# Expert weight loads split and moved behind the exponentials, with two smaller reorderings at the start and at the routing

**Profile.** The page is one execution under the profiler, slowest core; times in us unless marked ns, Lnnn a source line. Parts: engine busy times, 40 slices in busy tenths (PEclk is TensorE's granted clock), DMA queues, the critical chain, the costliest instruction groups (busy, mean ns, idle before and its releaser), DMA issues.

```text
span 313.4 us, 9489 instructions
## 1 busy us (share of the span) xinstructions
PE 247.3 (79%) x3619; PEld 204.0 (65%) x3619; DVE 189.5 (60%) x442; ACT 104.0 (33%) x375; POOL 147.9 (47%) x280
## 2 busy tenths in 40 slices
PE   0986869998699699879494322599999999999961
PEld 0765758787678688758384211487787877877830
DVE  2575547777367476846715374567777777777431
ACT  1113414355133525425233100084444444444400
POOL 2156286972867386588734205302444444443111
PEclk9999978999679979999987555599999999999977
DMA  7911947679394865821224102300111111110000
GB/s 206 227 59 32 328 109 281 196 224 325 118 310 147 285 234 175 315 90 47 64 68 162 39 21 66 107 2 5 53 51 54 50 48 54 56 47 17 30 4 0
DMA packets 14532, 36.87 MB, mean 118 GB/s; under 512 B 2708, under 2 KB 8295, under 8 KB 12312
## 3 DMA queue, kind: packets, MB, share of 16 engines
q10 hardware_dynamic: 2736, 17.88, 16.1%
q1 hardware_dynamic: 10088, 13.69, 15.1%
q0 software_dynamic: 1664, 4.71, 5.0%
HBM read 31.21 MB, written 5.52 MB: 117 GB/s over the span
## 4 chain that ended last, share of the span: by engine, by line
PE 53%; issue 16%; POOL 13%; DVE 10%; DMA 3%; SPq 2%; POOLq 1%; ACT 0%; DVEq 0%
PE ps L909 16%; PE ps L923 15%; PE ps L809 5%; POOL kblk L435 4%; DMA bv_sb<-in_bv 3%; PE ps L720 3%; PE ps L742 3%; PE ps L776 2%; DVE xn L1044 2%; PE ps L736 2%; POOL rstd L408 2%; PE ps L895 2%; PE ps L791 1%; POOL row_rstd L423 1%; PE ps L830 1%
## 5 line engine op out<-in xcount | busy, mean ns | idle before, releaser
L684 ACT ACTIVATE hidT<-ps,cur 128x64 f32<-128x64 f32 x208 | 45.5, 330 | 71.4 <-PE ps L909 70.0
L909 PEld LDWEIGHTS ps<-zT,w_cur 128*64 128x64 f32 x1664 | 52.1, 141 | 2.8 <-issue 1.2
L923 PE MATMUL ps<-w_sb,hidT 128*64 x208 | 51.1, 392 | 2.4 <-DVE w_cur L1225 2.4
L909 PE MATMUL ps<-zT,w_cur 128*64 128x64 f32 x1664 | 52.4, 225 | 0.7 <-issue 0.3
L926 PE MATMUL ps<-w_cur,hidT 128*64 128x256 f32 x208 | 51.1, 392 | 0.0
L533 POOL COPY cur<-cols_sb 128x12 f32 x26 | 14.4, 565 | 53.5 <-DVE yout L1259 32.8
L923 PEld LDWEIGHTS ps<-w_sb,hidT 128*64 128x64 f32 x208 | 27.3, 140 | 16.6 <-issue 6.1
L1216 DVE COPY w_cur<-w_sb 128x2048 f32 x26 | 31.8, 1224 | 6.3 <-PE ps L909 4.6
L720 PE MATMUL ps<-tokw,xT 128*114 128x256 f32 x132 | 32.9, 401 | 1.3 <-DVE z L973 1.3
L435 POOL TENSOR_TENSOR kblk<-kT,head_in_half 128x152 f32<-128x152 f32 x66 | 27.6, 454 | 10.1 <-ACT kT L578 10.1
L809 PE MATMUL ps<-vblk,probT 114*64 114x51 f32 (+3 forms) x528 | 21.4, 234 | 12.1 <-issue 8.4
(11 more groups left out here) (124 smaller groups left out, 413.1 us busy)
## 6 DMA issues: line engine op xcount, KB each, us to landing
w_sb<-in_w ACTq DMA_DIRECT2D x16, 1024.0 KB, 7.6
xin<-in_x SPq DMA_DIRECT2D x32, 108.0 KB
vstack<-value_rows SPq DMA_DIRECT2D x33, 96.0 KB
token_rows<-rowbuf SPq DMA_DIRECT2D x10, 231.6 KB
value_rows<-values SPq DMA_DIRECT2D x11, 114.0 KB
b_sb<-in_expert_b SPq DMA_DIRECT2D x1, 1024.0 KB, 6.2
tokw_in<-in_tok_w ACTq DMA_DIRECT2D x1, 768.0 KB, 4.2
vstack<-value_rows SPq DMA_DIRECT2D x33, 18.0 KB
```

The lines of the kernel that those rows point to most:

```text
L684: nc.scalar.activation(hidT[:, t % 2, k, w * WIN:(w + 1) * WIN], p_hid[w][:, k * WIN:(k + 1) * WIN], ACT.Relu, bias=cur[:, t % RING, w, 2 ...
L909: ins = nc.tensor.matmul(p_hid[w][lo:lo + WIN, m * WIN:(m + 1) * WIN], w1_cur[:, w, k, m * P + lo:m * P + lo + WIN], zT[:, t % 2, k, w * W ...
L923: nc.tensor.matmul(p_down[t % 2][0:WIN, :], hidT[:, t % 2, k, 0:WIN], w2_sb[:, bass.ds(e, 1), k, :].rearrange("p e n -> p (e n)"), start=k ...
```

**Old kernel.**

| what | value |
|---|---|
| median of 3 runs (lowest to highest) | 317.1 us (313.34 to 323.04) |
| profiled execution: time, span | 315.18 us, 313.4 us |
| mean granted TensorE clock | 0.895 |
| TensorE matmul busy | 247.3 us (79%) |
| VectorE busy | 189.5 us (60%) |
| GpSimd busy | 147.9 us (47%) |
| ScalarE busy | 104.0 us (33%) |
| DMA, mean over the span | 118 GB/s |

**Computes.**

```python
x = layernorm(patches, ln1_g, ln1_b)             # 32 x 36 rows of 768
x = layernorm(x @ W + bias, ln2_g, ln2_b) + pe   # 256 wide
h = concat([cls_tok, cls_token + cls_pos, x])    # 38 rows an image
q, k, v = split(layernorm(h) @ Wqkv.T + b)       # 16 heads of 16
h = h + softmax(causal(q @ k.T / 4)) @ v
x = layernorm(h)
aff = x @ centroids.T; e = argmax(aff); alpha = sigmoid(aff[e])
hid = relu((layernorm(x) * ln_g[e] + ln_b[e]) @ w1[e].T + b1[e])   # 1024 wide
h = h + x + alpha * (hid @ w2[e].T + b2[e])
```

**Change tried.** Three things are reordered; no arithmetic changes. (1) A weight load is now one 1 MB block instead of two. One is issued after the exponentials of each of the first ten tiles, and the last six go out together behind the loop's last turn, ahead of the last tile's `prob_out`. (2) In the set-up, the column means of the embedding weights come ahead of the first patch transposes on TensorE, their input and the first statistics ahead of the table's copies on VectorE, and the scaling of the query bias, which waits for all attention weights, goes behind the first `h_norm`. (3) On GpSimd the first gathers of the expert stage alternate with the copies of expert columns, and on VectorE both first-layer copies come ahead of the first `z_out`.

```diff
             pool.wait_ge(s_route, 1)
-            for t in range(ROWS_RING):
-                gather(t)
-
+            gather(0)
...
             pool.wait_ge(s_expert, 1)
             for t in range(RING):
                 columns(t)
+                gather(t + 1)
+            for t in range(RING + 1, ROWS_RING):
+                gather(t)
...
-            def load_expert(e):
-                act.dma_start(w1_sb[:, e, :, :].rearrange("p c n -> p (c n)"),
-                              w1[e * P:(e + 1) * P, :]).then_inc(s_w, 16)
-                act.dma_start(w2_sb[:, e, :, :].rearrange("p c n -> p (c n)"),
-                              w2[e * P:(e + 1) * P, :]).then_inc(s_w, 16)
+            def load_expert(n):
+                e = n % EXPERTS
+                to, source = (w1_sb, w1) if n < EXPERTS else (w2_sb, w2)
+                act.dma_start(to[:, e, :, :].rearrange("p c n -> p (c n)"),
+                              source[e * P:(e + 1) * P, :]).then_inc(s_w, 16)
...
-                if t < EXPERTS:
-                    load_expert(t)
                 exps(t)
                 if t + 1 < TILES:
+                    load_expert(t)
+                if t + 1 < TILES:
                     h_out(t + 1)
                 if t > 0:
                     zn_row(t - 1)
                     xn_out(t - 1)
+            for n in range(TILES - 1, 2 * EXPERTS):
+                load_expert(n)
             prob_out(TILES - 1)
...
-            pe.wait_ge(s_set, SETS)
-            x_turn(0)
             pe.wait_ge(s_lnmean, 1)
             for k in range(KX):
                 ins = nc.tensor.matmul(p_mean, ln1_mean[:, k:k + 1].to_broadcast([P, P]), tokw_in[:, k, :],
...
+            pe.wait_ge(s_table, 16)
+            x_turn(0)
...
+            pe.wait_ge(s_set, SETS)
             embed(0)
...
+            dve.wait_ge(s_embed_w, 16 * 2)
+            nc.vector.tensor_scalar(ln1_mean[:, :], ln1[:, 0, :], 1.0 / PATCH_DIM, None, ALU.mult).then_inc(s_lnmean, 1)
+            x_moments(0)
             dve.wait_ge(s_table, 16)
...
-            dve.wait_ge(s_attn_w, 16 * 4)
-            nc.vector.tensor_scalar(bqk_sb[:, 0:KD], bqk_sb[:, 0:KD], float(HEAD_DIM) ** -0.5, None, ALU.mult)\
-                .then_inc(s_bq, 1)
             dve.wait_ge(s_shift, 1)
             dve.wait_ge(s_const, 1)
             z_moments(0)
             h_moments(0)
             h_norm(0)
+            dve.wait_ge(s_attn_w, 16 * 4)
+            nc.vector.tensor_scalar(bqk_sb[:, 0:KD], bqk_sb[:, 0:KD], float(HEAD_DIM) ** -0.5, None, ALU.mult)\
+                .then_inc(s_bq, 1)
...
             first_weights(0, 0)
+            first_weights(0, 1)
             z_out(0)
-            first_weights(0, 1)
             second_weights(0)
```

More of the change, by code:

```diff
@@ L661, in _ @@
                     x_out(t + 2)
-                if t < EXPERTS:
+                exps(t)
+                if t + 1 < TILES:
                     load_expert(t)
-                exps(t)
                 if t + 1 < TILES:
@@ L1076, in _ @@
             dve.wait_ge(s_set, SETS)
-            dve.wait_ge(s_embed_w, 16 * 2)
-            nc.vector.tensor_scalar(ln1_mean[:, :], ln1[:, 0, :], 1.0 / PATCH_DIM, None, ALU.mult).then_inc(s_lnmean, 1)
-            x_moments(0)
             dve.wait_ge(s_colmean, 1)
```

**Predicted.** It took the attention loop to be bound by the values' round trip through device memory, sharing DMA engines with weight blocks. Minus 12 (loop), minus 2 (set-up), minus 2 (routing) and plus 2 (issues) gave minus 14: 303 us, between 296 and 312.

**Effect.** Run time went down by 4.8%.

The changed kernel took 300.1 us (median of 4, 297.65 to 303.29), where the kernel before took 317.2 us (median of 4, 313.34 to 323.04). The ratio is 0.952, with a 95% interval of 0.946 to 0.958; ratios with an interval go by the executions within 1.5% of the fastest of their kernel, and the two medians alone give 0.946. Executions of one kernel lie up to 10 us apart here. Two traces of the changed kernel suggest a reason: the one shown here has one long wait for the values and took 297.65 us, the one of experiment 5 has two and took 304.05 us.

What follows compares the result with a forecast made beforehand.

Steps and rivals of the forecast that it cites:

- The loop: Attention loop: half the weight data per tile, started behind the exponentials, removes about half of GpSimd's 25.3 us waits: minus 12 us.
- Half of the reason: Attention loop: half as much weight data moves in a tile; part of the minus 12 us, with no size of its own.
- the other half of the reason: Attention loop: weight loads start behind the exponentials, when the values have mostly landed; part of the minus 12 us.
- The price of a wait: Attention loop: about half of GpSimd's 25.3 us of waits for the values goes, counted as minus 12 us of time.
- The set-up: Set-up: weight means start earlier and the first z no longer stands behind the query bias: minus 2 us.
- The routing: Routing: VectorE's 5.0 us wait for the expert columns shortens, and the second gather becomes the limit: minus 2 us.
- The six issues: Behind the loop: six load issues of some 0.4 us each on ScalarE precede the last tile's transposed probabilities: plus 2 us.
- The way to the slower side: Behind the loop: last six blocks delay row stores, gathers and first expert weights; with another loop limit, about 320 us.
- The other limit that was named: Attention loop: GpSimd's and VectorE's chain becomes the limit, so little is won; part of the case of about 320 us.

Runs made afterwards that it cites:

- experiment 5: The changed kernel run again with nothing altered, on another chip: 304.5 us against 318.6 us for the kernel before, a ratio of the medians of 0.956.

**Why the prediction was right, and which of its reasons was not.**

The forecast was 303 us between 296 and 312; 300.1 us was measured, where the kernel before took 317.2. The main cause of the gain is that a tile of the attention loop now moves one 1 MB weight block, where it moved two. The values' round trip through device memory shares the DMA engines with those blocks, and GpSimd and TensorE wait for it. Of the 17.6 us by which the two profiled spans differ, 15.4 fall in the loop (131.7 to 116.3 us), and with no weight block in the loop no wait for the values was left.

All profiled loops side by side, from the first to the last value copy; the times are medians (of one execution in the last row), beside that of the kernel before on the same chip. The loop of 124.1 us is that of the longest of four executions:

| weight blocks in a tile | loop, us | waits of over 4 us for the values | time, us | kernel before, us |
|---|---|---|---|---|
| two, ahead of the exponentials (kernel before) | 131.7 | 6.42, 6.41, 5.18, 4.33 | 317.2 | |
| two, behind | 145.2 | 4.57, 9.10, 9.64, 9.67 | 326.2 | 322.1 |
| one ahead, one behind | 128.4 | 7.30, 4.15 | 306.9 | 318.6 |
| one, behind (changed kernel) | 116.3 | 6.66 | 300.1 | 317.2 |
| the same on another chip | 123.0 | 7.06, 6.42 | 304.5 | 318.6 |
| one, behind; set-up and routing as before | 124.1 | 6.02, 7.10 | 305.2 | 322.1 |
| one, ahead | 112.0 | none | 294.7 | 322.1 |
| none, all sixteen behind the loop | 115.0 | none | 317.0 | 322.1 |

On one chip all four combinations were measured: two blocks ahead 322.1 us, two behind 326.2, one ahead 294.7, one behind 305.2. The first and the last of these have the old set-up and routing, worth 4.3 us in the first two traces. With that taken off, an estimate, one block instead of two is worth some 23 to 25 us, and the place ahead instead of behind some 6 to 8 us.

- **The loop, forecast at minus 12 us, gave minus 15.4 us.** With the loads alone changed, the kernel already reached a ratio of 0.945 to the kernel before, the whole gain within the error. Half of the reason was right: fewer bytes in a tile. With two blocks a tile every loop took 128 us or more, with one or none 112 to 124 us. That the size came so near is partly luck: a second trace of the changed kernel has a loop of 123.0 us, which would be minus 8.7, and the other half of the reason was wrong.
- **The other half, that a block behind the exponentials finds the values landed, was wrong.** It finds this tile's values landed, but the next tile's are stored 3 to 4 us later and go out among its bytes. With two blocks there, a value store at 72.29 us was read back only at 81.69, and the kernel was slower than before (326.2 against 322.1 us). With one block ahead of the exponentials nearly every tile waits a little, at most 3.6 us, and the kernel took 294.7 us, by the medians 0.915 of the kernel before, against 0.946 and 0.956 for the two measurements of the block behind. SyncE's queue waited 18.3 us in ten tiles for its value stores to land there, and 40.8 us in the changed kernel. The three traces with one block behind also show where a long wait comes from. In all five of them the store was ready to be read back only after 6.3 to 7.2 us, so that the reading back started 0.7 to 1.6 us ahead of the next block and took 7.3 to 8.2 us to the value block; in no other tile of the three did the next block follow within 2.1 us. The gain came in spite of the place. The Trainium skill says, in DMA: Bandwidth & Descriptors, Queues, rings and completion order, that each DMA engine takes turns between the queues that have work for it, packet by packet; the traces agree in that a value store on SyncE's queue was ready after 2.3 us in nearly every tile with no block in the loop, and after 2.6 to 7.9 us where ScalarE's queue had issued one block some 3 to 4.6 us ahead of it; the taking of turns itself they do not show.
- **The price of a wait was mis-sized.** The waits fell by 10.9 us (25.3 to 14.4), nearly the 12 us that were forecast, and the loop by 15.4. The sum of the waits is a poor price: with one block ahead it was 17.4 us, more than in the changed kernel, and the loop was shorter. What costs is a wait long enough to leave TensorE idle, and the granted clock then falls as well. Three stretches of the changed kernel around its one long wait (columns: stretch, its length, busy us of PE, PEld, DVE, ACT and POOL with instructions, granted clock, DMA share, GB/s):

```profile
75.00:80.00 5.00, 4.80 (x35) 4.08 (x33) 3.88 (x11) 3.54 (x11) 0.46 (x2) 1.00 0.81 273
80.00:85.00 5.00, 1.20 (x26) 1.23 (x26) 0.00 (x0) 0.55 (x2) 2.72 (x4) 0.83 0.45 150
85.00:95.00 10.00, 10.00 (x84) 8.26 (x83) 5.90 (x16) 1.83 (x4) 8.52 (x18) 0.57 0.30 80
```

  TensorE is busy for 1.2 of 5 us, and over the next 10 us the mean clock is 0.57: from 84 to 93 us it stands at 0.50, that is at 1.2 instead of 2.4 GHz, with TensorE busy throughout. The tile with the wait of 6.66 us takes 19.0 us, where one without takes about 10.7: it costs 8.3 us. The clock over the whole span, in 40 slices, first in the changed kernel and then with the block ahead:

```profile
PEclk9999999999966999999955555999999999999977
```

```profile
PEclk9999999999999999997955555999999999999976
```

- **The set-up, forecast at minus 2 us, gave minus 2.5.** The first value copy starts at 24.95 instead of 27.49 us. The query bias no longer waits for a DMA, and takes 0.15 us behind the first `h_norm` instead of 1.50 ahead of the first z. In the five other traces with the new set-up the first value copy starts at 24.4 to 25.4 us, in the other one with the old set-up at 28.5.
- **The routing, forecast at minus 2 us, gave minus 1.8.** The first zT waits 0.8 us for TensorE instead of 5.0 us for the expert columns, and the second gather became the limit, as forecast: TensorE waits for it until 182.01 us, and the first expert matmul starts at 182.62. From the first gather to that matmul, both traces with the old order took 9.4 us, all six with the new one 7.4 to 7.6.
- **The six issues, forecast at plus 2 us, gave plus 2.2.** They took 3.9 us and not the 2.4 us of six times 0.4, but the transposes ahead of them were done 9.9 instead of 10.6 us after the value copy. From the last value copy to the first gather, the four traces with the six issues took 33.8 to 35.5 us, the three with none 31.6 to 32.6.
- **The way to the slower side,** that the last blocks land too late for the first expert weights, did not come about: the first weight copy started at 176.35 us, 1.3 us behind the first gather as in the kernel before (192.09 and 190.78), and that gather came 20.1 us after the last tile's attention product in both. With all sixteen blocks behind the loop the first weight copy did start late, 3.3 us behind the first gather (198.60 and 195.34). The other limit that was named, in the chain of GpSimd and VectorE, exists: without any weight load in it the loop still took 115.0 us. The changed kernel came near that, and the gain was not lost.

What stays open: why a store behind one block is ready after 2.6 us in one tile and after 7.9 in another, and so why one execution falls into one long wait and another into two. The two places of a single block were not measured side by side on one chip with all else equal, so what the place alone costs stays an estimate.

**What to carry to other kernels.**

Where a loop has a round trip through device memory in it, count the bytes of the background loads per turn first, and only then look for a place for them; a load placed behind this turn's trip may stand ahead of the next one's. Here many short waits, 17.4 us in all and none over 3.6, went with a shorter loop (112.0 us) than 14.4 us of waits with one of 6.66 among them, behind which TensorE's clock fell (116.3 us). So read single waits and the granted clock behind them, not the sum of waits.

**What the runs showed of the hardware that was not expected.**

- **Issues of large loads grow dearer in a row.** On ScalarE's queue a single 1 MB load took 0.34 us to issue, six in a row 3.90 us (0.65 each), sixteen 20.52 us (1.28 each).
- **A GpSimd instruction can hold up one of VectorE's.** VectorE's `xn` (114 x 256, f32) took 0.41 us alone and 1.33 us beside GpSimd's value blocks, ending 0.14 us behind them (77.86 and 77.72 us). This is the likely reason why the loop with no weight traffic, at 115.0 us, was no faster than the one with a block ahead, at 112.0 us; its last tile, which took 13.45 us where most of the others took 11.56, adds 1.9 us for a reason that was not looked into. The Trainium skill, in SBUF — State Buffer, Who interferes with whom, says that the two engines share a pair of ports that one of them holds alone; the trace agrees, with 1.33 us beside the value blocks and 0.41 without them.
- **A clock lost is not back at once.** After the one long wait of the changed kernel the clock was 0.57 over a stretch of 10 us in which TensorE was busy throughout; by single microseconds it stood at 0.50 from 84 to 93 us and at 1.00 from 94 us on. The Trainium skill, in TensorE: Matmul & The Clock Gate, Part 1, says that the slow clock is the resting state and activity ends it; the stretch agrees in that the clock rose again while TensorE worked, some 9 us after the work had set in.
